# Mixture-of-experts routing: square roots on ScalarE for the powers on GpSimd, and the first chunk of rows picked and partly scattered inside the routing stage

## The diff under test

In the routing stage the inverse root becomes a reciprocal on VectorE, a square root on ScalarE and four small operations on VectorE that refine it. The second inverse root, made per chunk before, is made once for all chunks at the stage's end. GpSimd's powers go, and its split of the shared weights moves to VectorE. The order on all engines changes with that: a chunk's logits are made behind its last batch, and VectorE finishes a chunk's scaling before it goes on. The picking code moves into a function of its own, with unchanged operations (left out below). Chunk 0 is picked within the routing stage, while chunk 2 goes through, and GpSimd issues the first 14 of the 128 scatters there. In the shared stage the other three chunks' picks begin two units earlier.

```diff
+EARLY = 14
...
-        with nc.sbuf_tensor("xnT", [P, B, T], F32) as xnT:
-            route_block(nc, {**env, "xnT": xnT})
-            shared_block(nc, {**env, "xnT": xnT})
+        with ExitStack() as routing:
+            for_routing = {**env, "xnT": routing.enter_context(nc.sbuf_tensor("xnT", [P, B, T], F32))}
+            picker = top_two(nc, routing, for_routing)
+            route_block(nc, for_routing, picker)
+            shared_block(nc, for_routing, picker)
...
-        minus_half = sb("minus_half", [P, CB])
...
-        COEF = 7
+        COEF = 8
...
-            pool.memset(ones[:, :], 1.0)
-            pool.memset(minus_half[:, :], -0.5).then_inc(consts, 1)
+            pool.memset(ones[:, :], 1.0).then_inc(consts, 1)
             pool.memset(zeros[:, :, :], 0.0).then_inc(consts, 1)
-            pool.wait_ge(consts, 1)
-            for c in range(CHUNKS):
-                t = slice(c * CB, (c + 1) * CB)
-                pool.wait_ge(coef_step, c * COEF + 1)
-                pool.tensor_tensor(coef[:, 1, t], coef[:, 0, t], minus_half[:, :], ALU.pow).then_inc(coef_step, 1)
-                if c == 2:
-                    pool.wait_ge(shared_hi_ready, 1)
-                    pool.tensor_tensor(shared_w[:, 0, 1], shared_raw[:, :, :], shared_w[:, 0, 0].bitcast(F32), ALU.subtract)
-                pool.wait_ge(coef_step, c * COEF + 6)
-                pool.tensor_tensor(r2[:, t], coef[:, 5, t], minus_half[:, :], ALU.pow).then_inc(coef_step, 1)
+            picker["scatter"](pool, 0, EARLY)
...
-                if n and n % CHUNK == 0:
-                    logits(n // CHUNK - 1)
-                if n > CHUNK and n % CHUNK == 1:
-                    turn_logits(n // CHUNK - 1)
-            logits(CHUNKS - 1)
+                if n % CHUNK == CHUNK - 1:
+                    c = n // CHUNK
+                    if c:
+                        turn_logits(c - 1)
+                    logits(c)
+                    if c == 1:
+                        pe.wait_ge(consts, 1)
+                        picker["count_before"](pe, 0)
             turn_logits(CHUNKS - 1)
...
-                act.wait_ge(coef_step, n // CHUNK * COEF + 3)
+                act.wait_ge(coef_step, (n // CHUNK + 1) * COEF)
...
-            for n in range(B + 1):
-                if n < B:
-                    normalise(n)
-                if n:
+            def root(done, of, into):
+                act.wait_ge(coef_step, done)
+                act.activation(into, of, ACT.Sqrt).then_inc(coef_step, 1)
+            for n in range(B):
+                if n % CHUNK == 0:
+                    t = slice(n * NB, n * NB + CB)
+                    root(n // CHUNK * COEF + 2, coef[:, 4, t], coef[:, 3, t])
+                normalise(n)
+                if n % CHUNK:
                     read_turned(n - 1)
-                if n == CHUNK:
+                if n % CHUNK == CHUNK - 1:
+                    read_turned(n)
+                if n == 2 * CHUNK - 1:
                     act.wait_ge(shared_loaded, 16)
                     act.activation(shared_w[:, 0, 0], shared_raw[:, :, :], ACT.Copy).then_inc(shared_hi_ready, 1)
+            root(CHUNKS * COEF + 4, coef[:, 4, :], coef[:, 3, :])
...
-            def parts(c):
-                t = slice(c * CB, (c + 1) * CB)
-                return moments[:, t, 0], moments[:, t, 1], *(coef[:, k, t] for k in range(6))
+            def plane(k, c):
+                return coef[:, k, c * CB:(c + 1) * CB]
+            def inverse_root(dst, v, first, scaled, scaled2, fix, done):
+                dve.wait_ge(coef_step, done)
+                dve.tensor_tensor(scaled, v, first, ALU.mult).then_inc(coef_step, 1)
+                dve.wait_ge(coef_step, done + 1)
+                dve.tensor_tensor(scaled2, scaled, first, ALU.mult).then_inc(coef_step, 1)
+                dve.wait_ge(coef_step, done + 2)
+                dve.tensor_scalar(fix, scaled2, -0.5, 1.5, ALU.mult, ALU.add).then_inc(coef_step, 1)
+                dve.wait_ge(coef_step, done + 3)
+                dve.tensor_tensor(dst, first, fix, ALU.mult).then_inc(coef_step, 1)
             def variance(c):
-                mean, var, ve, r, bias, vr, vrr, ve2 = parts(c)
                 dve.wait_ge(moments_ready, (c + 1) * CB)
-                dve.tensor_scalar(ve, var, EPS, None, ALU.add).then_inc(coef_step, 1)
+                dve.tensor_scalar(plane(0, c), moments[:, c * CB:(c + 1) * CB, 1], EPS, None,
+                                  ALU.add).then_inc(coef_step, 1)
+                dve.wait_ge(coef_step, c * COEF + 1)
+                dve.reciprocal(plane(4, c), plane(0, c)).then_inc(coef_step, 1)
             def coefficients(c):
-                mean, var, ve, r, bias, vr, vrr, ve2 = parts(c)
+                mean = moments[:, c * CB:(c + 1) * CB, 0]
                 done = c * COEF
+                inverse_root(plane(1, c), plane(0, c), plane(3, c), plane(4, c), plane(5, c), plane(6, c), done + 3)
+                dve.wait_ge(coef_step, done + 7)
+                dve.scalar_tensor_tensor(out=plane(2, c), in0=mean, scalar=-1.0, in1=plane(1, c),
+                                         op0=ALU.mult, op1=ALU.mult).then_inc(coef_step, 1)
+            def second_variance():
+                done = CHUNKS * COEF
+                v, r, scaled, scaled2 = (coef[:, k, :] for k in (0, 1, 4, 5))
+                dve.tensor_tensor(scaled, moments[:, :, 1], r, ALU.mult).then_inc(coef_step, 1)
+                dve.wait_ge(coef_step, done + 1)
+                dve.tensor_tensor(scaled2, scaled, r, ALU.mult).then_inc(coef_step, 1)
                 dve.wait_ge(coef_step, done + 2)
-                dve.scalar_tensor_tensor(out=bias, in0=mean, scalar=-1.0, in1=r,
-                                         op0=ALU.mult, op1=ALU.mult).then_inc(coef_step, 1)
+                dve.tensor_scalar(v, scaled2, EPS, None, ALU.add).then_inc(coef_step, 1)
                 dve.wait_ge(coef_step, done + 3)
-                dve.tensor_tensor(vr, var, r, ALU.mult).then_inc(coef_step, 1)
-                dve.wait_ge(coef_step, done + 4)
-                dve.tensor_tensor(vrr, vr, r, ALU.mult).then_inc(coef_step, 1)
-                dve.wait_ge(coef_step, done + 5)
-                dve.tensor_scalar(ve2, vrr, EPS, None, ALU.add).then_inc(coef_step, 1)
+                dve.reciprocal(scaled, v).then_inc(coef_step, 1)
+            def second_scale():
+                v, first, scaled, scaled2, fix = (coef[:, k, :] for k in (0, 3, 4, 5, 6))
+                inverse_root(r2[:, :], v, first, scaled, scaled2, fix, CHUNKS * COEF + 5)
...
+            def split_shared():
+                dve.wait_ge(shared_hi_ready, 1)
+                dve.tensor_tensor(shared_w[:, 0, 1], shared_raw[:, :, :], shared_w[:, 0, 0].bitcast(F32), ALU.subtract)
+            pick, PARTS = picker["pick"], picker["PARTS"]
+            for c in range(CHUNKS):
+                for j in range(1 if c else 0, CHUNK):
+                    n = c * CHUNK + j
+                    statistics(n)
+                    aggregate(n)
+                    if j == 1 and c >= 2:
+                        read_logits(c - 2)
+                    if (c, j) == (2, 1):
+                        picker["begin_vector"](dve)
+                        dve.wait_ge(consts, 1)
+                        dve.wait_ge(logits_read, 1)
+                        for part in range(PARTS - 1):
+                            pick(dve, 0, part)
+                    if (c, j) == (2, 2):
+                        pick(dve, 0, PARTS - 1)
+                variance(c)
+                if c < CHUNKS - 1:
+                    statistics((c + 1) * CHUNK)
+                    aggregate((c + 1) * CHUNK)
+                coefficients(c)
                 for j in range(CHUNK):
+                    normalise(c * CHUNK + j)
+                if c:
+                    read_logitsT(c - 1)
+            second_variance()
+            split_shared()
+            second_scale()
+            read_logits(CHUNKS - 2)
+            read_logitsT(CHUNKS - 1)
+            read_logits(CHUNKS - 1)
+def top_two(nc, ctx, env):
...
+    def scatter(pool, first, last):
+        for i in range(first, last):
+            tok, k = divmod(i, TOP_K)
+            if tok % CB == 0 and k == 0 or i == first:
+                pool.wait_ge(step, (tok // CB + 1) * STEPS)
+            pool.indirect_dma_start(slots_dram, bass.IndirectOffsetOnAxis(ap=slots[k][:, tok:tok + 1], axis=0),
+                                    xn[:, tok, :], None).then_inc(scattered, 16)
+    return locals()
...
     UNITS = 2 * env["HC"]
-    FIRST_UNIT = 2
+    FIRST_UNIT = 0
     PICK_UNITS = (CHUNKS - 1) * PARTS
...
-            if unit == -1:
-                for part in range(PARTS - 1):
-                    pick(dve, 0, part)
-            if unit == 1:
-                pick(dve, 0, PARTS - 1)
-            unit -= FIRST_UNIT
+            unit = n * UNITS + u - FIRST_UNIT
...
-            unit = n * UNITS + u
-            if unit == 1:
```

(194 more changed lines are left out.)

## What the kernel has to compute

```python
def body_of_reference(x, ...):          # x: (16, 512, 128), float32
    xn = _layernorm(x, axis=-1)
    return x + attn(xn, ...) + ffn(xn, ...)

def attn(x, ...):                        # normalises its input once more
    mu = jnp.mean(x, axis=-1, keepdims=True)
    var = jnp.mean(jnp.square(x - mu), axis=-1, keepdims=True)
    xn = (x - mu) * jax.lax.rsqrt(var + EPS) * ln_g + ln_b
    ...                                  # 16 heads of width 8, softmax over 512 keys

def ffn(x, ...):
    xf = x.reshape(-1, d)
    shared = jnp.zeros_like(xf)
    for i in range(sw1.shape[0]):        # 2 shared experts
        shared = shared + _ffn(xf, sw1[i], sw2[i], sw3[i])
    logits = xf @ router_w.T + expert_bias
    rw, sel = jax.lax.top_k(logits, 2)
    rw = softmax(rw)
    ...                                  # 8 experts, combine by rw, add shared
```

## The kernel as it stood

| what | value |
|---|---|
| time, median of 3 runs | 1258.04 us (1257.87 to 1258.41) |
| the profiled execution, its own time | 1259.29 us |
| its span in the profile | 1256.2 us |
| mean granted TensorE clock, share of full speed | 0.94 |
| PE busy | 1131.8 us (90%) |
| DVE busy | 1007.3 us (80%) |
| ACT busy | 882.1 us (70%) |
| POOL busy | 615.7 us (49%) |

### Its profile

How to read it: one execution, slowest core, us unless ns; L and a number is a source line. 1 busy time by engine, 2 the same in 40 slices (tenths; PEclk the granted TensorE clock), 3 DMA queues, 4 the chain that set the end, 5 groups by cost and what they waited for, 6 DMA issues and landing times.

```text
span 1256.2 us, 28256 instructions
## 1 busy us (share of the span) xinstructions
PE 1131.8 (90%) x8392; PEld 607.3 (48%) x8392; DVE 1007.3 (80%) x1914; ACT 882.1 (70%) x1624; POOL 615.7 (49%) x583
## 2 busy tenths in 40 slices
PE   3499996089999966999999999999999999999997
PEld 1277885067888853333444444444444444444332
DVE  6599975057887866669999999999999999999992
ACT  4455664067777741568888888888888888888887
POOL 4467777533333322235634644654653653563732
PEclk9799999589999985569999999999999999999999
DMA  7033633156666633113233323332333233323420
GB/s 223 26 103 122 206 126 115 42 155 177 177 186 183 185 95 67 26 36 77 65 67 84 67 58 78 68 69 65 76 72 66 65 76 68 68 67 68 94 51 28
DMA packets 111243, 117.66 MB, mean 94 GB/s; under 512 B 11600, under 2 KB 77520, under 8 KB 111184
## 3 DMA queue, kind: packets, MB, share of 16 engines
q1 hardware_dynamic: 102992, 100.14, 31.3%
q0 software_dynamic: 8192, 16.79, 4.4%
HBM read 47.68 MB, written 30.93 MB: 63 GB/s over the span
## 4 chain that ended last, share of the span: by engine, by line
PE 55%; issue 3%; ACT 2%; POOL 1%; DVE 1%; DMA 1%; POOLq 0%; ACTq 0%; SPq 0%; DVEq 0%
PE ps_out L511 21%; PE ps_t L498 17%; PE ps_s L489 9%; PE ps_t L462 2%; PE ps_s L462 1%; PE ps_t L480 1%; PE ps_s L520 1%; PE ps_t L481 1%; PE ps_t L482 1%; DVE maxima L681 1%; ACT oT L622 1%; ACT probs L641 1%; POOL routed L361 1%; DMA q_stack<-q_terms 0%; POOL xaT_lo L392 0%
## 5 line engine op out<-in xcount | busy, mean ns | idle before, releaser
L681 DVE TENSOR_REDUCE maxima<-ps_s 128x1 f32<-128x512 f32 x1024 | 641.1, 685 | 79.9 <-PE ps_s L489 75.8
L641 ACT ACTIVATE probs<-ps_t 128x512 f32<-128x512 f32 x1024 | 552.3, 596 | 93.4 <-PE ps_t L498 81.8
L511 PE MATMUL ps_out<-probs,v_one 128*18 128x256 f32 x4096 | 328.4, 394 | 8.1 <-ACT oT L622 4.7
L498 PE MATMUL ps_t<-q_stack,k_stack 32*128 32x512 f32 x1024 | 274.5, 505 | 1.4 <-ACT probs L641 1.4
L489 PE MATMUL ps_s<-k_stack,q_stack 32*128 32x512 f32 x1024 | 226.9, 414 | 7.4 <-DMA q_stack<-q_terms 6.1
L498 PEld LDWEIGHTS ps_t<-q_stack,k_stack 32*128 32x128 f32 x1024 | 107.9, 185 | 196.8 <-ACT probs L641 142.9
L1226 POOL DMA_INDIRECT slots_dram<-xn,slot_in x128 | 135.6, 1059 | 61.1 <-issue 41.2
L511 PEld LDWEIGHTS ps_out<-probs,v_one 128*18 128x18 f32 x4096 | 69.5, 96 | 186.1 <-ACT probs L641 113.3
L361 POOL DMA_INDIRECT routed<-routed_dram,slot_tile x128 | 123.4, 964 | 36.9 <-issue 34.7
L1421 POOL TENSOR_TENSOR t_w<-t_w_raw,t_w 128x768 fp32r<-128x768 f32 x39 | 72.2, 1851 | 130.8 <-ACT t_w L1517 130.8
L489 PEld LDWEIGHTS ps_s<-k_stack,q_stack 32*128 32x128 f32 x1024 | 119.9, 192 | 15.0 <-DVE maxima L681 7.0
(11 more groups left out here) (172 smaller groups left out, 1690.6 us busy)
## 6 DMA issues: line engine op xcount, KB each, us to landing
k_stack<-k_terms SPq DMA_DIRECT2D x64, 256.0 KB, 3.7
q_stack<-q_terms SPq DMA_DIRECT2D x64, 256.0 KB, 4.1
t_w_raw<-experts_dram SPq DMA_DIRECT2D x39, 384.0 KB, 3.3
t_xt<-slots_dram SPq DMA_DIRECT2D x39, 256.0 KB, 3.8
routed_dram<-t_y_out SPq DMA_DIRECT2D x39, 256.0 KB, 3.4
xn<-x_dram SPq DMA_DIRECT2D x16, 256.0 KB, 5.3
s_xt<-xnT SPq DMA_DIRECT2D x16, 256.0 KB, 2.9
s_res<-x_dram SPq DMA_DIRECT2D x16, 256.0 KB, 3.1
```

The source lines that it names most:

```text
L498: pe.matmul(ps_t[:, t_bank(b, off), :], k_stack[rows, g, m * P:(m + 1) * P], q_stack[rows, g, :], start=True, stop=True, tile_position=(j ...
L511: mm = pe.matmul(ps_out[j * ROWS:j * ROWS + 2 * PAIR_ROWS, cols], v_one[:, par, m, g * GROUP + j, c0:c0 + 2 * PAIR_ROWS], probs[:, m, j, c ...
L641: act.activation(probs[:, m, j, :], ps_t[:, t_bank(b, off), :], ACT.Exp).then_inc(t_freed, 1)
L681: dve.tensor_reduce(maxima[:, par, j * NB + n:j * NB + n + 1], ps_s[:, at, :], AX_X, ALU.max).then_inc(s_freed, 1)
```

## On the chip

The edit saved 2.2% of the run time.

The kernel took 1229.92 us as the median of four runs (1229.34 to 1231.42), beside 1257.95 us for the kernel before on the same chip: a ratio of 0.9781, with a 95% interval of 0.9764 to 0.9798. That is 28.0 us less; the spans of the two profiled executions differ by 28.7 us (1256.2 and 1227.5).

A forecast was written before the change was run, and what follows sets the result against it. The prediction took GpSimd's scatter to bound the shared stage: 12.3 us of waiting and 19.5 us of rows, together 31.8 us, less a routing stage 4 us longer, gave -28 us. It forecast 1230 us, range 1224 to 1239.

The forecast's parts named there:

- the scatter's chain: Shared stage: GpSimd's scatters set the time, by when they start, how many remain and their pace, 1.39 us a row.
- The wait at the opening: Shared stage's opening: about 12.3 of the 12.7 us that GpSimd waits while chunk 0 is picked go.
- The rows: Shared stage: 14 scatter rows fewer at 1.39 us each, 19.5 us less.
- The routing stage: Stage ahead of the shared stage: expected to end near 60.5 us, 4 us later than before.
- four waits for a power of 2.90 us: Routing stage: four waits for GpSimd's powers, 2.90 us each, go, against about 15 us of added VectorE work.
- The strongest counter-case: Routing stage: ScalarE swaps tables around five roots, first pick waits, stage ends near 90 us; about 1260 us, slower 0.03.
- the sum of -28 us: Whole kernel: 31.8 us gained from wait and rows, against a routing stage 4 us longer.
- The first early row: Routing stage: the fourteen early scatters run from about 38 us to near 57.5, just inside the stage.
- The pick of chunk 1: Shared stage: needed within 18 rows, 25 us; expected after about 21 us, so no new stall.
- the other engines would end at nearly the same moment as the scatter: Shared stage's end: the other engines, relieved of one pick, finish nearly with the scatter, so little more can come.

## Afterwards

### Why the prediction was right

**The main cause.** The shared stage ends when GpSimd has issued its indirect scatters, and the change lets it issue 114 instead of 128 there and begin at once. With the fourteen early rows put back into that stage, and everything else as changed, the kernel took 1248.5 us instead of 1229.9: 18.6 of the 28 us are those rows. The rest is the time that GpSimd stood idle at the stage's opening while chunk 0 was picked: 12.7 us before, 0.7 after, of which the longer routing stage takes back 3.1.

**What bounds the stage.** The forecast took the scatter's chain for the path of the shared stage, though VectorE is busy for 80% of the span: in the trace of before SP waited 34.8 us at the stage's end, for GpSimd alone. It held: the 28.7 us by which the profiled span shrank all lie ahead of the routed stage's first load, and what comes behind took 1006.0 us in both.

**The wait at the opening**, forecast at -12.3 us, was -12.1 in the traces. **The rows**, forecast at 14 times 1.39, that is -19.5 us, were -18.7: the pace stayed at 1.39 us (157.43 us over 113 steps), but that figure spreads one pause of 3.1 us over all rows, and this pause, now 3.4 us, didn't go with the fourteen. Between the last scatter and the next load another 1.1 us went that the forecast didn't have: the drain with which GpSimd ends the stage took 0.14 us instead of 1.29.

**The routing stage**, forecast 4 us longer, became 3.1 us longer (59.8 instead of 56.6). Without the early pick and rows, with only the square roots and the new order, it ended at 53.7, and the kernel took 1253.9 us beside 1258.4: so the roots and the order give 2.9 us, and the pick takes back some 6. The forecast counted four waits for a power of 2.90 us as gone; three of these waits were only 0.9 to 1.0 us on VectorE, which went on with the next statistics meanwhile, and the four came to 5.9 us. With the split of the shared weights went one collision that the forecast didn't price; how much of the 2.9 us it is, no run isolates. In the timeline of the kernel before, a coefficient step of 16 columns on VectorE lasts as long as GpSimd's weight split beside it:

```profile
32.74 3.42 POOL L821 TENSOR_TENSOR shared_w<-shared_raw,shared_w 128x1536 fp32r<-128x1536 f32 x1
32.81 3.38 DVE L923 SCALAR_TENSOR_TENSOR coef<-moments,coef 128x16 f32<-128x16 f32 x1 [0.93 <-POOL coef L817]
```

The same step takes 0.17 to 0.18 us in the other chunks. The Trainium skill ("SBUF — State Buffer", section "Who interferes with whom") says that a VectorE instruction with two SBUF inputs contends with a GpSimd instruction that reads SBUF, that the ports they share are an exclusive lock, and that the order of issue decides who blocks; this pair agrees with it: VectorE's step began 0.07 us behind the split and ended 0.03 us behind it. In the changed kernel the split takes 1.70 us on VectorE and begins at 53.57 us, when GpSimd's last early row has ended.

**The strongest counter-case** of the forecast was that ScalarE would swap its function table around each of the five roots. It didn't come: the routing stage has one table load, and the next is that of the shared stage. Groups of the changed kernel up to 70 us (busy us, mean ns | idle before, releaser):

```profile
L874 ACT ACT_TABLE_LOAD x1 | 1.3, 1283 | 0.7 <-PEq L1704 0.7
L1581 ACT ACT_TABLE_LOAD x1 | 1.3, 1283 | 0.0
L874 ACT ACTIVATE coef<-coef 128x16 f32<-128x16 f32 (+1 forms) x5 | 1.1, 220 | 20.8 <-DVE coef L928 20.8
```

Five roots cost 1.1 us of ScalarE. The Trainium skill ("ScalarE: Activation LUTs", section "Table sets: the hidden batching unit") says that cheap functions such as copy and identity are in every set; the trace agrees, since copies, scalings and roots alternate on one table.

**The steps that were mis-sized.** The terms of the sum missed in both directions: the wait at the opening gave 0.2 us less than forecast and the rows 0.8 less, the routing stage cost 0.9 less and the drain gave 1.1 that the forecast didn't have. That the sum of -28 us met the measured 28.0 so closely is in part luck. The first early row was forecast near 38 us and the fourteenth to end near 57.5; they came at 35.2 and 53.0. The pick of chunk 1 was forecast 21 us behind the opening, against 25 us until GpSimd needs it; it came 23.7 behind it, and GpSimd's nineteenth row began 24.65 behind it. The forecast had four microseconds to spare there and the kernel has one. That the other engines would end at nearly the same moment as the scatter was right to 4.7 us, the time that SP still waits for GpSimd.

**Were the roots needed?** With the powers left on GpSimd and the pick and the fourteen rows in the routing stage all the same, the kernel took 1243.7 us: the powers stood ahead of the rows in GpSimd's order, the first row began at 48.6 us instead of 35.2, and the stage ended at 76.1 instead of 59.8. That is 13.8 us more than the changed kernel, but still 14.7 us less than the kernel before. The roots and the new order bring 4.4 us by themselves; so, if the order alone loses nothing, 9.4 us or more of what the pick and the rows gain depend on the roots. This holds for the one order of powers and rows that was run.

**What stays open.** With eighteen early rows the kernel took 1236.9 us, 7.0 us more than with fourteen, though the last scatter ended 0.3 us sooner: 11.6 us in which no engine was busy followed it, where the changed kernel has 2.7. In that stretch GpSimd's drain at the stage's end took 9.04 us instead of 0.14, and it began after the last row had landed. Sixteen small instructions more on GpSimd ahead of the scatters left the stretch and the drain as they were (11.6 and 9.04 us; the kernel took 1238.3 us). So it doesn't move with the place of the scatters among GpSimd's instructions, as far as sixteen of them tell; whether it hangs on the eighteen early rows or on the 110 later ones, and why the drain is so long, no run here shows.

### What to carry to other kernels

Where a queue of equal issues on one engine outlasts all others, look for idle time of that engine in the stage ahead, and see first what in its own order stands before the issues: here fourteen scatters in the gap made the kernel 14.7 us faster with two powers per chunk still on GpSimd, and 28 us faster without them. Price such a move per issue, from first start to last, and then check the next bound: after this change the pick of the next chunk is 1 us ahead of its use and the other engines 4.7 us ahead of the stage's end, so the same step has little left to win; four more rows, tried, lost 7.0 us, in a drain that neither bound foretold.

### What the runs showed of the hardware

- GpSimd paused 3.1 to 3.4 us, instead of 0.3, before exactly the 114th indirect scatter of the shared stage in all five profiled kernels that have so many there, also where fourteen had gone out in the routing stage. In the kernel before it stands between the starts at 223.55 and 227.61 us; in the changed kernel the 114th is the last. The cause is open.
- With 110 scatters there, the way from the last scatter's end to the next stage's first load took 11.6 us instead of 2.7 to 3.8, twice, with no engine busy; 9.04 us of it, both times, were GpSimd's drain. Where the 114th scatter was the last, the drain took 0.14 us, and with 128 scatters 1.29 to 1.30.
- A power of 128 x 16 elements on GpSimd took 2.90 us; the root in its place on ScalarE 0.21, its reciprocal on VectorE 0.25, and the four steps that refine it 0.16 to 0.19 each on average.
- TensorE's granted clock was 0.50 of full speed, its lower level of 1.2 GHz, when the routed stage began, in the kernel before (43.6 us after the end of its work in the shared stage) and in the changed one (13.1 us after it): the shorter idle time gave nothing back there.
